# Node stages of a graph network: edges in windows of 192 per 128 nodes, sums transposed

**Trace summary.** The page is one execution under the profiler, slowest core; times in us unless marked ns, Lnnn a source line. Parts: engine busy times, 40 slices in busy tenths (PEclk is TensorE's granted clock), DMA queues, the critical chain, the costliest instruction groups (busy, mean ns, idle before and its releaser), DMA issues. The chain is left out here.

```text
span 2747.5 us, 62726 instructions
## 1 busy us (share of the span) xinstructions
PE 2248.8 (82%) x15214; PEld 1974.3 (72%) x15214; DVE 1938.9 (71%) x5645; ACT 1187.5 (43%) x3630; POOL 1773.0 (65%) x1780
## 2 busy tenths in 40 slices
PE   8899999999939999999936888888882777777675
PEld 4588778778728988988926878778772666666564
DVE  8546555666679999999924555555552888888886
ACT  6323223323306666766632444344440444444444
POOL 7677757773015555555548888888826888888881
PEclk9899889999969999999968989899895787777887
DMA  2357656666424444545415666666643777777774
GB/s 63 102 147 166 154 138 159 158 152 145 119 59 148 149 148 149 153 148 153 138 56 159 178 176 176 178 180 174 177 137 94 203 207 203 197 204 199 202 204 124
DMA packets 444538, 424.09 MB, mean 154 GB/s; under 512 B 105617, under 2 KB 390065, under 8 KB 444422
## 3 DMA queue, kind: packets, MB, share of 16 engines
q1 hardware_dynamic: 234292, 224.26, 28.3%
q0 software_dynamic: 51872, 101.51, 15.9%
q10 hardware_dynamic: 158258, 96.93, 12.0%
HBM read 287.05 MB, written 135.43 MB: 154 GB/s over the span
## 5 line engine op out<-in xcount | busy, mean ns | idle before, releaser
L1246 PEld LDWEIGHTS bank<-l_win,l_hot 128*128 128x128 f32 x7056 | 955.4, 215 | 73.4 <-issue 38.5
L933 POOL DMA_INDIRECT l_g_rows<-z,l_idx x784 | 844.0, 1077 | 225.9 <-issue 217.6
L1246 PE MATMUL bank<-l_win,l_hot 128*128 128x96 f32 (+1 forms) x7056 | 942.4, 297 | 0.0
L1068 DVE SCALAR_TENSOR_TENSOR l_hot<-l_win,base,l_numbers 128x768 f32<-128x768 f32 x588 | 614.3, 1046 | 311.7 <-DMA l_win<-rows 311.4
L578 POOL DMA_INDIRECT msg<-in_x,ends_i x392 | 372.1, 949 | 124.4 <-issue 119.2
L1243 PE MATMUL bank<-l_zr,ident 128*128 128x384 f32 x392 | 210.5, 625 | 262.9 <-DVE l_hot L1068 259.3
L1298 ACT ACTIVATE l_acc<-bank,dinv 128x96 f32<-128x96 f32 x784 | 202.3, 340 | 350.5 <-PE bank L1246 350.5
L960 POOL TENSOR_TENSOR l_acc<-l_acc,rowp 128x384 f32<-128x384 f32 x98 | 125.5, 1280 | 323.3 <-ACT l_acc L1285 323.3
L1320 ACT ACTIVATE l_o_rows<-l_acc,l_lift,l_inv 128x96 f32<-128x96 f32 x784 | 302.0, 458 | 59.6 <-DVE l_lift L1107 59.3
L1243 PEld LDWEIGHTS bank<-l_zr,ident 128*128 128x128 f32 x392 | 71.2, 227 | 274.9 <-DVE l_hot L1068 259.4
L388 DVE COPY g_cols<-bank 96x512 f32<-96x512 f32 x98 | 67.3, 687 | 244.7 <-PE bank L689 231.3
(11 more groups left out here) (192 smaller groups left out, 3711.5 us busy)
## 6 DMA issues: line engine op xcount, KB each, us to landing
l_win<-rows SPq DMA_DIRECT2D x588, 147.0 KB
z<-l_z_out ACTq DMA_DIRECT2D x196, 192.0 KB, 2.0
rows<-l_g_rows POOLq DMA_DIRECT2D x98, 384.0 KB
l_zr<-z SPq DMA_DIRECT2D x196, 192.0 KB
shared<-in_x SPq DMA_DIRECT2D x294, 72.0 KB
rows<-msg ACTq DMA_DIRECT2D x49, 392.0 KB
xc<-in_xT SPq DMA_DIRECT2D x98, 192.0 KB
l_xc<-in_xT SPq DMA_DIRECT2D x98, 192.0 KB, 2.9
```

What stands on the lines that cost most here:

```text
L933: nc.gpsimd.indirect_dma_start(g_rows[:, s, u, :], None, z_of, bass.IndirectOffsetOnAxis(idx[:, s, u:u + 1], axis=0),).then_inc(gathered[s ...
L1068: V.scalar_tensor_tensor(hot[:, s, j * WINDOW:(j + 1) * WINDOW].rearrange("p w t m -> p w (t m)"), wide(win[:, s, j, :, DST], 2 * P), base ...
L1246: last = T.matmul(ps_a[s % 2][:, u * width:(u + 1) * width], hot[:, s, u // 2 * WINDOW + w, u % 2, :], win[:, s, u // 2, w, 0:width], star ...
```

**Starting point.**

| | before |
|---|---|
| median of 3 runs | 2754.17 us (2746.45 to 2756.67) |
| the profiled execution, its span | 2749.21 us, 2747.5 us |
| mean granted TensorE clock | 0.876 |
| TensorE busy | 2248.8 us (82%) |
| VectorE busy | 1938.9 us (71%) |
| ScalarE busy | 1187.5 us (43%) |
| GpSimd busy | 1773.0 us (65%) |
| DMA traffic | 424.09 MB, mean 154 GB/s |

**Reference program.**

```python
def _mlp(h, W, b, gamma, beta):
    h = relu(h @ W + b)
    mu = mean(h, axis=0); var = mean(square(h - mu), axis=0)
    return gamma * (h - mu) * rsqrt(var + EPS) + beta
# layer 0
node_feat = _mlp(x, W_node, ...)
edge_feat = _mlp(edge_attr, W_edge, ...)
message = _mlp(concatenate([x[src], x[dst], edge_feat], axis=1), W_msg, ...)
x = layernorm(x + segment_sum(message, dst) + node_feat)
# two convolutions, with self-loops added to src and dst
def gcn_conv(x, W, b):
    dinv = rsqrt(deg)
    return segment_sum((x @ W)[src] * dinv[src] * dinv[dst], dst) + b
h = prelu(gcn_conv(x, W1, b1), a)
h = prelu(gcn_conv(h, W2, b2), a)
out = layernorm(x + h)
```

**Patch.** The function for the three node stages is replaced by two, one for stage 0 and one for the convolutions; the message stage keeps its work, apart from tables and constants that it prepares. Each tile of 128 nodes gets a window of 192 edges of its own (96 partitions, two edges each), and the sums come out transposed, features on partitions and nodes in columns. In stage 0 one product of the sum with a combined matrix gives the centred rows, the rows of z and the degree. In the convolutions the node's own z row is read from a tensor that stays in SBUF; the scale by the square root of the degree is left out before the PReLU (it passes through it) and comes in afterwards; bias times that root enters as a 97th row of the product. Gathered groups are stored by SyncE, and the halves of a group are loaded when the next group has been stored, two groups behind. Loops are written out. The core of the diff:

```diff
@@ build_program @@
-WINDOW = 3
-WIN = WINDOW * P
+SPAN = XP * XW
+AHEAD = 3 * COLS
...
-        for layer in range(3):
-            with ExitStack() as c2:
-                node_layer(nc, maker(c2, f"l{layer}_"), ...)
+            z_res = c3.enter_context(nc.sbuf_tensor("z_res", [P, chunks, C], F32))
+                first_layer(nc, maker(c2, "l0_"), ...)
+            for layer in (1, 2):
+                    conv_layer(nc, maker(c2, f"l{layer}_"), ...)
@@ first_layer: SyncE @@
...
+        def stores(h):
+            sp.wait_ge(x_set, HALF * (h + 1))
+            sp.dma_start(x1_tab[h * COLS:(h + 1) * COLS, :].rearrange("(t p) c -> p t c", p=P), x_rows[:, h % OS]).then_inc(x_out[h % OS], 16)
+            sp.wait_ge(z_low, 2 * (h + 1))
+            sp.wait_ge(z_high, 2 * (h + 1))
+            sp.dma_start(z_tab[h * COLS:(h + 1) * COLS, :].rearrange("(t p) c -> p t c", p=P),
+                         z_res[:, h * HALF:(h + 1) * HALF, :]).then_inc(z_out, 16)
+        for i in range(halves + 3):
+            if i < halves:
+                loads(i)
+            if 0 <= i - 3:
+                stores(i - 3)
@@ first_layer: VectorE @@
+        def hots(h):
+            dve.wait_ge(win_in[h % WS], 16 * HALF * (h // WS + 1))
+            if h >= 2:
+                dve.wait_ge(summed, h - 1)
+            V.scalar_tensor_tensor(hot[0:XP, h % 2], wide(win[:, h % WS].rearrange("p u w c -> p (u w) c")[:, :, DST], P), float(h * COLS),
+                                   numbers[:], ALU.subtract, ALU.is_equal).then_inc(hot_set, 1)
+        def sums_and_x(h):
+            dve.wait_ge(summed, h + 1)
+            dve.wait_ge(xc_in[h % XS], 16 * (h // XS + 1))
+            if h >= 2:
+                dve.wait_ge(rows_set, h - 1)
+            V.scalar_tensor_tensor(y[0:C + 1, h % 2], ps_a[h % 2][0:C + 1, :], msx[:, 0:1], xc[:, h % XS, :], ALU.mult, ALU.add).then_inc(y1, 1)
+        def add_own(h):
+            dve.wait_ge(own_relu, h + 1)
+            dve.wait_ge(y1, h + 1)
+            V.scalar_tensor_tensor(y[0:C, h % 2], own[:, h % 2], nsc[:, 0:1], y[0:C, h % 2], ALU.mult, ALU.add).then_inc(y_set, 1)
+        def scales_of(h):
+            s = h % 2
+            four = slice(h * HALF, (h + 1) * HALF)
+            dve.wait_ge(roots, h + 1)
+            if h >= 2:
+                dve.wait_ge(x_set, HALF * (h - 1))
+                dve.wait_ge(z_low, 2 * (h - 1))
+                dve.wait_ge(z_high, 2 * (h - 1))
+            V.reciprocal(inv[:, s], dev[:, s]).then_inc(rstd_set, 1)
+            dve.wait_ge(deg_root, 2 * h + 2)
+            V.reciprocal(dinv[:, four], sqs[:, four]).then_inc(dinv_set, 1)
+            dve.wait_ge(rstd_set, h + 1)
+            V.tensor_tensor(to_x[:, s], inv[:, s], sqs[:, four], ALU.mult).then_inc(scales, 1)
+            dve.wait_ge(dinv_set, h + 1)
+            V.tensor_tensor(to_z[:, s], inv[:, s], dinv[:, four], ALU.mult).then_inc(scales, 1)
+            dve.wait_ge(scales, 2 * h + 2)
+            V.scalar_tensor_tensor(lift[:, s], mv[:, s, :, 0], -1.0, to_x[:, s], ALU.mult, ALU.mult).then_inc(lifted, 1)
+        def high_z(h):
+            for u in (2, 3):
+                V.tensor_scalar(z_res[:, h * HALF + u, :], of_tile(h, u)[:, C:2 * C], to_z[:, h % 2, u:u + 1], None, ALU.mult).then_inc(z_high, 1)
+        def statistics(h):
+            s = h % 2
+            dve.wait_ge(rows_set, h + 1)
+            if h >= 2:
+                dve.wait_ge(mv_set, HALF * (h - 1))
+            for u in range(HALF):
+                V.bn_stats(ln[:, s, u], of_tile(h, u)[:, 0:C]).then_inc(ln_set, 1)
+        def moments(h):
+            s = h % 2
+            if h >= 2:
+                dve.wait_ge(lifted, h - 1)
+                dve.wait_ge(roots, h - 1)
+            for u in range(HALF):
+                dve.wait_ge(ln_set, HALF * h + u + 1)
+                V.bn_aggr(mv[:, s, u, :], ln[:, s, u, :]).then_inc(mv_set, 1)
+        hots(0)
+        for i in range(halves + 2):
+            if i + 1 < halves:
+                hots(i + 1)
+            if i < halves:
+                sums_and_x(i)
+            if i >= 2:
+                scales_of(i - 2)
+            if i < halves:
+                add_own(i)
+            if i >= 2:
+                high_z(i - 2)
+            if 1 <= i <= halves:
+                statistics(i - 1)
+                moments(i - 1)
@@ first_layer: TensorE @@
+        def sum_edges(h):
+            pe.wait_ge(hot_set, h + 1)
+            if h >= 2:
+                pe.wait_ge(y1, h - 1)
+            for u in range(HALF):
+                for w in range(XW):
+                    last = T.matmul(ps_a[h % 2][0:C + 1, u * P:(u + 1) * P], win[:, h % WS, u, w, 0:C + 1], hot[0:XP, h % 2, u * XW + w, :],
+                                    start=(w == 0), stop=(w == XW - 1))
+            last.then_inc(summed, 1)
...
+        def products(h):
+            pe.wait_ge(y_set, h + 1)
+            if h >= 2:
+                pe.wait_ge(x_set, HALF * (h - 1))
+                pe.wait_ge(z_low, 2 * (h - 1))
+                pe.wait_ge(z_high, 2 * (h - 1))
+            for u in range(HALF):
+                last = T.matmul(of_tile(h, u), y[:, h % 2, u * P:(u + 1) * P], comb[:], start=True, stop=True)
+            last.then_inc(rows_set, 1)
...
@@ conv_layer: GpSimd @@
+        for g in range(groups):
+            if g >= GS:
+                pool.wait_ge(rows_in[g % GS], 16 * (g // GS))
+            for u in range(2 * HALF):
+                c = g * 2 * HALF + u
+                nc.gpsimd.indirect_dma_start(g_rows[:, g % GS, u, :], None, z_of,
+                                             bass.IndirectOffsetOnAxis(ends_i[:, 0, c:c + 1], axis=0)).then_inc(gathered[g % GS], 16)
@@ conv_layer: SyncE @@
+        def store(g):
+            sp.wait_ge(gathered[g % GS], 16 * 2 * HALF * (g // GS + 1))
+            sp.dma_start(rows[g * 2 * COLS:(g + 1) * 2 * COLS, 0:C].rearrange("(u p) c -> p u c", p=P), g_rows[:, g % GS]).then_inc(rows_in[g % GS], 16)
...
+        def loads(h):
+            s = h % WS
+            lows = [sp.value_load(lo_i[0:1, h * HALF + u:h * HALF + u + 1], min_val=0, max_val=area + (chunks - 1) * SPAN) for u in range(HALF)]
+            if h >= WS:
+                sp.wait_ge(summed, h - WS + 1)
+            for u, low in enumerate(lows):
+                sp.dma_start(win[0:XP, s, u], rows[bass.ds(low, SPAN), :].rearrange("(p w) c -> p w c", w=XW)).then_inc(win_in[s], 16)
+            if layer == 2:
+                x = h % XS
+                if h >= XS:
+                    sp.wait_ge(y_set, h - XS + 1)
+                sp.dma_start(x_rows[:, x], x1_tab[h * COLS:(h + 1) * COLS, :].rearrange("(t p) c -> p t c", p=P)).then_inc(x_in[x], 16)
+        for g in range(groups + 2):
+            if g < groups:
+                with sp.If(flag == 0):
+                    store(g)
+            if g >= 2:
+                stored = min(g - 1, groups - 1)
+                sp.wait_ge(rows_in[stored % GS], 16 * (stored // GS + 1))
+                for k in range(2):
+                    loads(2 * (g - 2) + k)
@@ conv_layer: VectorE @@
+        def hots(h):
+            s = h % WS
+            dve.wait_ge(win_in[s], 16 * HALF * (h // WS + 1))
+            if h >= 2:
+                dve.wait_ge(summed, h - 1)
+            for u in range(HALF):
+                for w in range(XW):
+                    V.tensor_scalar(hot[0:XP, h % 2, u * XW + w, :], iota_i[0:XP, :], float((h * HALF + u) * P), win[0:XP, s, u, w, DST:DST + 1],
+                                    ALU.add, ALU.is_equal).then_inc(hot_set, 1)
+        def slopes(h):
+            s = h % 2
+            dve.wait_ge(summed, h + 1)
+            if h >= 2:
+                dve.wait_ge(z_ps, h - 1)
+            V.tensor_scalar(part[:, s, 0], ps_s[s][0:C, :], 0.0, slope[:, 0:1], ALU.min, ALU.mult).then_inc(t_set, 1)
+            dve.wait_ge(t_set, h + 1)
+            V.scalar_tensor_tensor(part[:, s, 1], ps_s[s][0:C, :], 0.0, part[:, s, 0], ALU.max, ALU.add).then_inc(h_set, 1)
+        def add_x(h):
+            s = h % 2
+            dve.wait_ge(rows_set, h + 1)
+            dve.wait_ge(x_in[h % XS], 16 * (h // XS + 1))
+            if h >= 2:
+                dve.wait_ge(o_set, HALF * (h - 1))
+            V.tensor_tensor(y[:, s].rearrange("p t c -> p (t c)"), ps_z[s][:, 0:HALF * C], x_rows[:, h % XS].rearrange("p t c -> p (t c)"), ALU.add).then_inc(y_set, 1)
...
+        def moments(h):
+            s = h % 2
+            if h >= 2:
+                dve.wait_ge(lifted, h - 1)
+                dve.wait_ge(roots, h - 1)
+            for u in range(HALF):
+                dve.wait_ge(ln_set, HALF * h + u + 1)
+                V.bn_aggr(mv[:, s, u, :], ln[:, s, u, :]).then_inc(mv_set, 1)
+            dve.wait_ge(mv_set, HALF * (h + 1))
+            V.tensor_tensor(dev[:, s], mv[:, s, :, 1], sqs[:, h * HALF:(h + 1) * HALF], ALU.add).then_inc(var_set, 1)
...
+        hots(0)
+        for i in range(halves + 2):
+            if i + 1 < halves:
```

(196 more changed lines are left out.)

741 lines of the change are left out of this document (322 added, 419 removed).

**Predicted.** The prediction took VectorE to bound stage 0, GpSimd's gathers to pace both convolutions, and VectorE to run nearly as slow in the second: 830 us unchanged + 530 + 560 + 575 = 2495 us; predicted 2490 us, range 2380 to 2620.

**After the run.** Change in run time: +15.8%.

The kernel after takes 3191.74 us (median of 4 runs, 3166.42 to 3201.51) against 2755.42 us of the kernel before beside it: a ratio of 1.158, 95% interval 1.150 to 1.165. It is slower by 16%, and the forecast was 2490 us.

A forecast was written before the change was run, and what follows sets the result against it.

The forecast's parts named there:

- The step that failed: Stage 0: VectorE sets its pace, at 5.4 us per half against 5.77, so 530 us against 565.
- VectorE's term: Stage 0: VectorE's work of 5.4 us per half, with 1,024-column one-hots at about 1.45 us and four aggregations replacing statistics arithmetic.
- The first convolution: Paced by GpSimd's 392 gathers at 1.353 us, 530 us, plus some 30 us start and drain: 560 us, not 693.
- The second convolution: VectorE at 5.0 to 5.7 us per half, nearly the gathers' pace, up to 560 us: 575 us against 662.
- The feared other side: Smaller DMA pieces fill DMA and waits between engines stretch every half to 7 us: 2850 us; slower given 0.08.

**Why the prediction was wrong.**

- **The main cause: a store's wait ahead of the loads in SyncE's queue.** In stage 0 SyncE issues the loads of half i+1 only behind the stores of half i-3. VectorE builds the one-hots of half i+1 from these loads and only then makes the scales of half i-2; ScalarE needs the scales to write x of half i-2; and the store of that x, for which SyncE waits, stands ahead of the loads of half i+2. Loads, one-hots, scales, x rows and store thus ran one after another, 1154 us for 98 halves, 11.8 us each. SyncE stood 528.6 us in that wait. With the stores issued one half later and the same DMAs, the wait was 6.0 us, stage 0 fell from 1154 to 645 us and the kernel from 3191.74 to 2653.96 us; with the stores moved to GpSimd's idle queue stage 0 took 503 us and the kernel 2509.21 us, less than the 2755.42 us before.

- **The step that failed** was that stage 0 "is VectorE's", and so "5.4 us per half against 5.77: 530 us". It priced what the formerly full engine would do and took for granted that another queue would feed it. SyncE was never priced, although the diff put two stores, four register reads (of the window starts) and four window loads of each half into its one program, where before it had two reads and two window loads and ScalarE issued the stores. SyncE's own work is the 11.7 us of a half less the 5.4 us of waiting, 6.3 us, more than the 5.4 us that were forecast for the whole half. So even without the loop this queue, not VectorE, sets the stage: 645 us with the stores one half later. With the stores on GpSimd's queue SyncE still waited for almost nothing (0.8 us between its loads) and issued a half's loads every 5.0 us, against VectorE's 4.45 us of work, so by the trace the 503 us too are at SyncE's pace. The Trainium skill, "DMA: Bandwidth & Descriptors", section "Anatomy of one DMA — SWDGE (gpsimd) path", says that DMA engines do not wait on semaphores and that any such wait happens on the issuing sequencer before dispatch. This trace agrees: while the store waited 528.6 us in all, the loads behind it were not issued, and once their turn came they had no wait of their own.

- **VectorE's term was over-sized.** 5.4 us per half were forecast, 4.47 measured (438.14 us over 98 halves). The one-hots took 1.22 us, not 1.45; four aggregations together cost 0.36 us per half. The gain that the forecast put at 35 us in stage 0 (from 565 us, between narrower marks, to 530) was there to be had, and larger: from 614 to 503 us with the stores on GpSimd's queue.

- **The first convolution came out right, in part by luck.** 560 us were forecast, 559 measured. The forecast was 530 us of gathers and 30 us for start and drain. A gather came every 1.263 us instead of the 1.353 expected, so 392 of them took 495 us, and the stage ended 65 us after the last one; two misses of some 35 us cancelled. SyncE, which the forecast had not priced here either, had a part in the rest: with one window start read instead of four it took 533 us.

- **The second convolution was forecast too low,** 575 us against 650. VectorE was held to be the pace at 5.0 to 5.7 us per half, but its work was only 359.3 us, 3.7 per half. SyncE, which waited only some 33 us in 610, was the nearer limit; the forecast had noted that the load of z rows goes, not that two more window loads per half come. The evidence is the kernel that reads one window start per half in place of four: there the stage took 597 us (one run). What holds it there stays open.

- **The feared other side was partly named, and for the wrong reason.** The forecast's way to a slower kernel was that DMA fills up with smaller pieces and that waits between engines stretch every half to 7 us, 2850 us in all (98 halves at 7 us in three stages and its 830 us beside them would make 2888). Packets under 512 bytes did rise from 105,617 to 463,825, but the DMA share in stage 0 fell from 0.47 to 0.30, and the same packets went through in 645 us once the order was changed. "Waits between engines" was the right kind, at 60% of the size measured in stage 0 and without its place.

- **TensorE's clock followed, it did not lead.** In stage 0 the granted clock was 0.97 before, 0.69 after (a mean between its two levels of 1.2 and 2.4 GHz, while TensorE waited for one-hots) and 0.98 with the stores on GpSimd's queue. A summing matmul has a median of 418 ns in the kernel after and of 273 with the stores on that queue, yet TensorE's sums are not in the loop: those of half i+1 begin behind its one-hots and are used only in the next period.

- **Left open:** edges read two stored groups behind, and not one, was not tried by itself. Nor was a kernel with the stores on GpSimd's queue and fewer register reads, which would test whether SyncE still sets stage 0 there. The 32 us that the message stage took more in the profiled execution have no cause here.

**What to carry to other kernels.**

When a change moves DMA issue to another engine, write down that engine's program for one step, with its waits, register reads and issues, and price it like any compute engine. A store that waits for the end of the pipeline must not stand ahead of the loads that feed its start: give it another queue, or put it so many steps later that its data is ready when its turn comes. And in the trace, an engine that idles before its first operation of each step, with a load's landing as the releaser, asks for the wait list of the queue that issued the load.

**What the runs showed of the hardware.**

- A register read on SyncE is not small. In the kernel after, the read itself has a median of 268 ns, with 152 ns of register work behind it; between the last store and the first load, four of them took 3.0 us in the period shown, longer than the 1.9 us median from a window load's issue to its landing. The Trainium skill, "DMA: Bandwidth & Descriptors", section "Issuing engines are not separate DMA queues", calls the time to initiate a DMA usually small beside the DMA itself. For a single DMA this trace agrees: the issue of a window load took 0.32 us (median), its landing 1.9. But the reads and the seven issues of a half added up to 6.3 us of SyncE's work, more than VectorE's 4.47 us.
- Moving stores of identical size to GpSimd's queue cost nothing visible: the issue of one took 0.75 us of GpSimd (0.39 us of SyncE for the store of x before), 196 of them 146.73 us in a stage where it had been idle, and VectorE's work in the stage stayed the same (436.17 us, 438.14 with the stores on SyncE). The same 388.01 MB went in 565,737 packets instead of 656,680.
